# Eight experts on one core: the order of the split parts on VectorE and GpSimd, and a longer ring of Gelu pieces

### What is the reference?

```python
xe = xn[None, :, :] * ln_g[:, None, :] + ln_b[:, None, :]
h = jax.nn.gelu(jnp.einsum('end,edh->enh', xe, W1) + b1[:, None, :], approximate=False)
y = jnp.einsum('enh,ehd->end', h, W2) + b2[:, None, :]
y_tok = jnp.transpose(y, (1, 0, 2))
sel = jnp.take_along_axis(y_tok, top_idx[:, :, None], axis=1)     # top 2 of 8
out = (weights[:, :, None] * sel).sum(axis=1)
```

### Which lines change?

The ring has seven pieces instead of four; the three new ones lie in `tabs` and `convw`, and the first Gelu that writes one waits until the router's weights have been stored from there. On POOL, an expert's odd high parts come first, with the two sums of expert e-2 after the first and the second of them, the high part of the second weights between the third and the fourth, and the input and first weights of expert e+2 after the fourth. On DVE, the low parts of pieces 0 to 3 come first, then the next input's and weights' low parts, then pieces 4 to 7, then the second weights' low part.

```diff
-        hid_ring = (aT[:, 0:HALF], aT[:, HALF:N], arena[:, 8 * N:8 * N + HALF], arena[:, 8 * N + HALF:9 * N])
+        hid_ring = (aT[:, 0:HALF], aT[:, HALF:N], arena[:, 8 * N:8 * N + HALF], arena[:, 8 * N + HALF:9 * N],
+                    tabs[:, 4 * N:4 * N + HALF], tabs[:, 4 * N + HALF:5 * N],
+                    convw[:, :, :].rearrange("p k c -> p (k c)")[:, 19 * P:23 * P])
+        RING = len(hid_ring)
...
-            return cut(hid(1), e, c) if e in (0, E - 1) else hid_ring[c % 4]
+            return cut(hid(1), e, c) if e in (0, E - 1) else hid_ring[(2 * FC * (e - 1) + c) % RING]
...
+            def high_part(e, c):
+                pool.wait_ge(*at("m2_hidden", 2 * FC * e + c + 1))
+                if e == 1:
+                    pool.wait_ge(*at("m2_low", cell(e, c)[0] + FC + 1))
+                copy(cut(hid_high[:, e % 2], e, c), hidden(e, c)).then_inc(S("m2_high_pool"), 1)
+            def add_scaled(e, i):
+                pool.wait_ge(*at("m2_scaled", 2 * e + i + 1))
...
+                pool.tensor_tensor(v, v, halves(scaled)[i], ALU.add).then_inc(S("m2_summed"), 1)
...
-            for e in range(E):
-                if 1 <= e < E - 1:
-                    expert_input(e + 1)
-                    w_high(e + 1)
-                if e < E - 1:
-                    second_high(e)
-                    for c in range(1, 2 * FC, 2):
...
-                if e >= 2:
-                    for i in range(2):
...
+            second_high(0)
+            for e in range(E - 1):
+                for c in range(1, 2 * FC, 2):
+                    high_part(e, c)
+                    if c <= 3 and e >= 3:
+                        add_scaled(e - 2, c // 2)
+                    if c == 5 and e:
+                        second_high(e)
+                if e + 2 < E:
+                    expert_input(e + 2)
+                    w_high(e + 2)
+            for e in (E - 3, E - 2):
+                for i in range(2):
+                    add_scaled(e, i)
...
-                        if 1 <= e < E - 1 and n >= 2 * FC + 4:
-                            act.wait_ge(*at("m2_low", n - 3))
+                        if 1 <= e < E - 1 and n >= 2 * FC + RING:
+                            act.wait_ge(*at("m2_low", n + 1 - RING))
+                        if n == 2 * FC + 4:
+                            act.wait_ge(*at("cw_stored", 16))
...
                 if e:
+                    hidden_lows(e, range(FC))
                     x_low(e + 1)
                     w_low(e + 1)
-                second_low(e)
-                hidden_lows(e)
-                if e:
+                    hidden_lows(e, range(FC, 2 * FC))
+                    second_low(e)
                     scale_outputs(e - 1)
                 else:
+                    second_low(0)
+                    hidden_lows(0, range(2 * FC))
```

More of the change, by code:

```diff
@@ L719, in second_high @@
                 copy(w2part[:, e % 2, 0, :, :], fw2[:, e, :, :]).then_inc(S("m2_w2_high"), 1)
+            def high_part(e, c):
[5 more added lines that the diff above has]
+                pool.wait_ge(*at("m2_scaled", 2 * e + i + 1))
+                if i == 0 and e >= 2:
+                    pool.wait_ge(*at("m2_summed", 2 * (e - 1)))
+                v = halves(out_sum)[i]
+                pool.tensor_tensor(v, v, halves(scaled)[i], ALU.add).then_inc(S("m2_summed"), 1)
             expert_input(0)
             expert_input(1)
-            for e in range(E):
-                if 1 <= e < E - 1:
-                    expert_input(e + 1)
-                    w_high(e + 1)
-                if e < E - 1:
-                    second_high(e)
-                    for c in range(1, 2 * FC, 2):
[L730 to L733, removed]
-                if e >= 2:
-                    for i in range(2):
[L736 to L740, removed]
+            second_high(0)
[12 more added lines that the diff above has]
+                    add_scaled(e, i)
             def count(dst, pattern, mult):
@@ L2094, in second_low, with hidden_lows @@
                                   ALU.subtract).then_inc(S("m2_w2_low"), 1)
-            def hidden_lows(e):
+            def hidden_lows(e, cells):
                 if e >= 2:
                     dve.wait_ge(*at("m2_fc2", 2 * (e - 1)))
-                for c in range(2 * FC):
+                for c in cells:
                     dve.wait_ge(*at("m2_hidden", 2 * FC * e + c + 1))
```

### Where does the old version spend its time?

How to read it: one execution, slowest core, us unless ns; L and a number is a source line. 1 busy time by engine, 2 the same in 40 slices (tenths; PEclk the granted TensorE clock), 3 DMA queues, 4 the chain that set the end, 5 groups by cost and what they waited for, 6 DMA issues and landing times.

```text
span 511.6 us, 9656 instructions
## 1 busy us (share of the span) xinstructions
PE 460.2 (90%) x3493; PEld 337.1 (66%) x3493; DVE 351.4 (69%) x893; ACT 250.0 (49%) x500; POOL 196.8 (38%) x239
## 2 busy tenths in 40 slices
PE   5999999899899999987698889987889999999984
PEld 4277776536577777765497676855569764677973
DVE  3878887468966668838366799666772673866466
ACT  1758787263355655561183766566641225110630
POOL 7742235204512423213252566766666243321000
PEclk9999999899999999998799799999999999889998
DMA  7000000000000000026000032222131000000001
GB/s 286 29 2 2 1 3 1 1 2 2 0 1 3 1 1 2 2 70 259 1 1 2 1 106 82 83 82 69 38 101 42 21 1 0 2 1 1 0 1 41
DMA packets 5784, 17.21 MB, mean 34 GB/s; under 512 B 602, under 2 KB 1762, under 8 KB 5354
## 3 DMA queue, kind: packets, MB, share of 16 engines
q1 hardware_dynamic: 5738, 16.60, 9.5%
HBM read 16.04 MB, written 0.56 MB: 32 GB/s over the span
## 4 chain that ended last, share of the span: by engine, by line
PE 64%; DVE 16%; ACT 8%; issue 7%; POOL 4%; POOLq 0%; DVEq 0%; ACTq 0%
PE ps L1051 57%; PE ps L1209 3%; PE ps L1061 3%; ACT aT L963 2%; ACT arena_r L967 2%; ACT arena L963 1%; DVE kr L2082 1%; POOL arena_r L540 1%; DVE tabs_parts L2103 1%; DVE nmx L1979 1%; PE ps L1179 1%; DVE arena L1882 1%; ACT arena L919 1%; DVE nmx L2183 1%; DVE st L1738 1%
## 5 line engine op out<-in xcount | busy, mean ns | idle before, releaser
L1051 PE MATMUL ps<-kr,qr 128*128 128x512 f32 (+3 forms) x328 | 96.5, 404 | 13.3 <-ACT arena_r L967 9.8
L1051 PEld LDWEIGHTS ps<-kr,qr 128*128 128x128 f32 x328 | 60.4, 193 | 36.6 <-ACT arena_r L967 11.4
L1979 DVE TENSOR_REDUCE nmx<-ps 128x1 f32<-128x512 f32 x64 | 43.6, 684 | 18.7 <-PE ps L1051 18.2
L906 ACT ACTIVATE pT<-ps 128x512 f32<-128x512 f32 x64 | 38.2, 598 | 35.7 <-PE ps L1051 34.6
L605 POOL TENSOR_TENSOR tabs<-vaug,ones 128x151 f32<-128x151 f32 x32 | 14.6, 455 | 61.4 <-PE ps L1051 39.6
L1051 PE MATMUL ps<-first 128*128 128x256 f32 (+2 forms) x132 | 35.7, 416 | 0.7 <-issue 0.4
L817 ACT ACTIVATE pT<-ps,lowbias,islow 128x512 fp32r<-128x512 f32 x32 | 24.5, 780 | 23.6 <-PE ps L1051 22.0
L1882 DVE CUSTOM_DVE_ANT_0 arena<-ps,tabs 128x320 f32<-128x320 f32 (+1 forms) x64 | 28.9, 458 | 9.5 <-PE ps L1051 9.4
L963 ACT ACTIVATE aT<-ps,first 128x512 f32<-128x512 f32 x24 | 16.8, 701 | 34.9 <-DVE tabs_parts L2103 18.9
L874 ACT ACTIVATE arena<-arena,nmx 128x320 f32<-128x320 f32 (+1 forms) x64 | 32.3, 533 | 2.4 <-DVE nmx L1882 2.4
L1209 PE MATMUL ps<-ident,arena 128*64 128x128 f32 (+2 forms) x176 | 30.2, 276 | 0.8 <-DVE pT L1847 0.6
(11 more groups left out here) (345 smaller groups left out, 1107.5 us busy)
## 6 DMA issues: line engine op xcount, KB each, us to landing
fw<-in_m_w_dram SPq DMA_DIRECT2D x2, 2048.0 KB, 10.1
fw<-in_m_w_dram SPq DMA_DIRECT2D x16, 256.0 KB, 3.0
xT<-cw_rows_dram SPq DMA_DIRECT2D x4, 512.0 KB
convw<-in_convw_dram SPq DMA_DIRECT2D x1, 1600.0 KB, 10.8
convw<-cw_rows_dram SPq DMA_DIRECT2D x3, 512.0 KB, 4.0
rows<-in_rows_dram SPq DMA_DIRECT2D x1, 584.0 KB, 6.7
xT<-in_xT_dram SPq DMA_DIRECT2D x1, 512.0 KB, 3.5
out_dram<-aK SPq DMA_DIRECT2D x2, 256.0 KB, 2.3
```

The costliest lines, as they stand in the source:

```text
L906: act.activation(pT[:, u % 8, :], ps[:, 4 + u % 2, :], ACT.Exp).then_inc(S("n1_p"), 1)
L1051: return pe.matmul(dst, lhsT, rhs, start=start, stop=stop, skip_group_check=True)
L1979: dve.tensor_reduce(nmx[:, s // NH8, s % NH8:s % NH8 + 1], ps[:, s % N1_S, :], AX.X, ALU.max, negate=True).then_inc(S("n1_nmx"), 1)
```

### How long did it take before?

| | before |
|---|---|
| time, median of 3 runs (lowest to highest) | 511.35 us (511.29 to 511.71) |
| profiled execution: its own time, and its span | 513.29 us, 511.6 us |
| busy: TensorE, VectorE, ScalarE, GpSimd | 460.2 (90%), 351.4 (69%), 250.0 (49%), 196.8 us (38%) |
| granted TensorE clock, mean of the span | 0.97 |
| chain that ended last: PE, DVE, ACT, POOL | 64%, 16%, 8%, 4% |

### What was expected?

The prediction took a ring of dependences, with no engine full, to bound the middle experts, and TensorE after the change. It summed 511.4 - 13 + 3 to about 501 us, range 497 to 507.

### What happened to the run time?

About level: a run takes 0.39% less time than it did.

| | before | after |
|---|---|---|
| time, median of 20 runs each (lowest to highest) | 511.36 us (509.85 to 514.05) | 509.41 us (507.62 to 512.11) |
| ratio, after to before, with 95% interval | | 0.9961 (0.9947 to 0.9976) |
| profiled execution: its own time, and its span | 513.29, 511.6 us | 509.87, 508.1 us |
| busy: TensorE, VectorE, ScalarE, GpSimd | 460.2, 351.4, 250.0, 196.8 us | 459.5, 367.0, 251.6, 208.3 us |
| granted TensorE clock, mean of the span | 0.970 | 0.963 |

The change makes the kernel 0.4% faster, by 2 us, where 10 were forecast. VectorE does the same work and is busy 15.6 us longer, GpSimd 11.5 us. Single runs of either kernel differ by over 4 us, so the layer and the distance between experts, read from the traces, tell more than one time does.

What follows compares the result with a forecast made beforehand.

Steps and rivals of the forecast that it cites:

- a loop through scaling, sums, next input, its low part, weights' parts and first low part: Middle experts: this ring of dependences, ending at the fifth Gelu, was said to set the 14.68 us period; the change cuts it.
- TensorE would then set the pace at 11.4 us: Middle experts after the change: TensorE's 48 products need 11.4 us, saving 3.3 us in each of about four experts, 13 us.
- give back some 0.7 us per expert: DVE beside POOL nearly all the time, almost as full as TensorE: a loss of about 3 us in all.
- strongest case for a slower end: All eight low parts at 1.09 us: DVE needs 14.6 us an expert, copy waits add 1 each; 515 us; slower: chance 0.07.

### Why was the prediction wrong?

The prediction said that a loop through scaling, sums, next input, its low part, weights' parts and first low part sets 14.7 us per expert. That was right in kind: with the new order the input's part waits for nothing, and the distance between experts falls to 13.5 us, with four ring pieces as with seven.

It said that TensorE would then set the pace at 11.4 us, with little waiting. That was wrong. VectorE sets it: it is busy for all of the 13.52 us, where it was busy for 10.20 of 14.68, and TensorE waits 6.6 us in the layer for its weight parts. (The 11.4 is itself a little high, as it counts the pipelined end of a group of products as work: where nothing held TensorE after the change, its second stages began 11.07 and 10.95 us apart.)

The step that failed is the term "give back some 0.7 us per expert" for VectorE beside GpSimd. It measured 2.1 us (13.52 - 11.4), and with that four experts gain 4.6 us and not 10.4. The prediction put VectorE just under TensorE's 11.4 us, at most 1.2 above the 10.20 of before; it rose by 3.3. It had the stretched duration, 1.09 us for a low part, but not for all of them: the eight low parts went from 5.5 to 8.9 us, 1.11 each. Its own strongest case for a slower end used 1.09 for all eight and came near the truth, 14.6 us for VectorE against 13.5; it added waits for GpSimd's copies, which VectorE does not show, and a stretch of the two scalings, which keep their 1.27 us.

The main cause of the small gain is therefore that the new order takes away VectorE's waits and lays its two-input operations beside GpSimd's reads of SBUF, where each is held for the other's transfer. The low parts show it in steps: 0.68 us alone, 1.09 beside a copy of 512 columns, 1.52 beside the input of 1024, 1.78 beside a sum. Undisturbed, VectorE's next operation starts 0.60 us after one on 512 columns and 1.13 after the input's part, so its twelve operations on 512 columns and that part need 8.3 us per expert. Beside them lie GpSimd's six copies at 0.41, one input at 0.84 and two sums at 0.73 and 1.10, 5.1 us. Together that is 13.5 us, the distance measured. In the kernel before, only four VectorE operations of an expert were stretched, by 1.6 us in all. Three runs show it from outside. With the odd high parts moved from GpSimd to ScalarE the distance fell to 12.0 us and the kernel took 503.2 us. With one more copy of 1024 columns on GpSimd the distance was 13.95 us; with a fill of the same tile, which reads nothing, 13.10. TensorE's clock does not explain the distance: it was 13.52, 13.51 and 13.51 us at granted clocks of 1.00, 0.87 and 1.00.

The Trainium skill, "SBUF — State Buffer", section "Who interferes with whom", says that a VectorE instruction with two SBUF inputs contends with a GpSimd instruction that reads SBUF, not with one that only writes it, and that one with at most one SBUF input, outside the modes that use two ports, does not contend. The traces agree: 1.52 us beside the copy, 0.68 beside the fill, and 0.68 for a scaling, with or without a sum beside it.

The rest of the difference between forecast and result is smaller. The gain per expert, 1.16 us in some four experts, makes 4.6 us; the layer lost 4.1 (98.45 to 94.39) in one profile and 3.2 (95.22) in a second. The medians moved by 2.0 and, in a second set of runs, by 2.8 us. In the first pair of profiles the layer began 1.65 us later after the change, behind instructions that the change does not touch, with a granted clock of 0.77 against 0.83 at 230 to 260 us; how much of the medians' difference such shifts make is not settled. The ring alone, in the old order, took 506.4 us, and the new order with four ring pieces 507.2: in these runs the whole change, at 508.5 and 509.4, is slower than either half of it, and why is open.

### What carries over to other kernels?

Before moving work on VectorE and GpSimd to run side by side, count for each unit of work VectorE's own time plus what GpSimd's operations that read SBUF add to its two-input operations (here 8.3 + 5.1 us against the 11.4 hoped for); if the sum is above the pace hoped for, idle time turns into longer operations and not into speed. A duration of one operation that comes in steps is the sign of it: the size of the step tells which operation of the other engine ran beside it. Moving some of those reads to an engine that does not meet them (here ScalarE, 16 Gelus an expert instead of 12) made a gain of 8 us out of one of 2 to 3.

### What did the runs show of the hardware?

GpSimd's operations beside VectorE's two-input ones are stretched as well: the next input took 1.21 us before and 2.66 after, and a high part between 0.62 and 1.58. A GpSimd fill ran beside a two-input operation of VectorE and cost it nothing (0.68 us).

After waits of 2.2 to 3.1 us TensorE's next products sometimes ran slowly. In the changed kernel, behind a wait of 2.34 us, 24 products took 7.34 us against 5.7, some of them at the lower of the clock's two levels (1.2 and 2.4 GHz); the granted clock of the four microseconds from 350 us on is 0.66 in the mean:

```profile
350.02 7.34 PE L1067 MATMUL ps<-kr,qr 128*128 128x512 f32 x24 [2.34 <-DVE qr L2103]
...
363.54 5.72 PE L1067 MATMUL ps<-kr,qr 128*128 128x512 f32 x24 [0.64 <-DVE qr L2103]
...
377.05 5.73 PE L1067 MATMUL ps<-kr,qr 128*128 128x512 f32 x24 [2.33 <-DVE qr L2103]
```

```profile
350.00:354.00 4.00, 3.98 (x12) 3.21 (x13) 4.00 (x5) 2.65 (x5) 3.88 (x3) 0.66 0.01 2
```

The next wait was shorter by as much (0.64 us), since VectorE set the pace; at the last expert, where nothing follows that could hide it, such a stretch in the second profile of the changed kernel cost 1.6 us. Behind the wait of 2.33 us the clock stayed up, and with one more copy on GpSimd it did so behind 2.70 and 2.71 us. Behind the waits of at most 1.33 us in the kernel before it never fell inside the layer. The other stretch of lower clock in the first profile of the changed kernel, 0.64 at 304 to 308 us, has no such wait close before it.
